# Moving the first expert tile ahead of the logits' turn in a fused transformer kernel

### What does this kernel compute?

```python
def _ffn(x, w_shared_in, w_shared_out, w1_shared, w2, w_gate, gate_bias):
    fx = x.reshape(S, Cx)
    shared_out = _swiglu(fx @ w_shared_in) @ w_shared_out
    logits = fx @ w_gate + gate_bias
    probs = softmax(logits)
    top_val, top_idx = top_k(probs, 2)
    wdense = zeros((S, 8)).at[arange(S)[:, None], top_idx].add(top_val)
    hid = _swiglu(fx @ w1_shared)
    for e in range(8):
        routed_out = routed_out + wdense[:, e:e + 1] * (hid @ w2[e])
    return shared_out + routed_out

x = _layernorm(x + fft_convolution(x, L0_attn_t))      # taps of 512 steps
x = _layernorm(x + _ffn(x, ...L0...))
x = _layernorm(x + decaying_convolution(x, phazor))    # a recurrence over time
x = _layernorm(x + _ffn(x, ...L1...))
```

### Which lines change?

In units 3 to 14 the first of the four expert tiles of unit n comes earlier in TensorE's order. In the even ones up to 12 it stands ahead of the logits' turn; in the others it stands between the routed gate product and the routed up product of unit n+1. The squares of the convolution's rows of unit 0 are made by ScalarE at the end of slot 3, behind their means, as those of other units are, and GpSimd takes their root ahead of `turn_state` there. One transpose group ahead of the units, `channels(1, 3)`, moves from inside a transform block to behind it.

```diff
-SPLIT = 3
+EARLY_TILE = range(3, LAST)
...
-            def experts(n, between):
+            def expert_tile(n, t):
+
+                last_ = tile_rows(y_ps[n % 2], n, t)
+                if t == TILES - 1:
+                    last_.then_inc(y_ready, 1)
+
+            def first_expert_tile(n):
 
                 l = n // GROUPS
                 pe.wait_ge(centred, (l + 1) * (1 + EXPERTS))
...
                 pe.wait_ge(h_done, 2 * n + 1)
+                expert_tile(n, 0)
+
+            def other_expert_tiles(n, between):
+
                 for t in range(TILES):
-                    last_ = tile_rows(y_ps[n % 2], n, t)
-                    if t == TILES - 1:
-                        last_.then_inc(y_ready, 1)
+                    if t:
+                        expert_tile(n, t)
                     for act_between in between.get(t, ()):
                         act_between()
...
                     if 0 <= n - 2 < GROUPS:
                         channels(2, n - 2)
+                    if n in EARLY_TILE and n - 1 in ROUTE_SLOT:
+                        first_expert_tile(n)
                     if n - 1 in ROUTE_SLOT:
                         turn_logits(ROUTES_OF[ROUTE_SLOT[n - 1]][0])
                     if 2 <= n + 1 < UNITS:
-                        hidden_routed(n + 1)
+                        routed_gate(n + 1)
+                        if n in EARLY_TILE and n - 1 not in ROUTE_SLOT:
+                            first_expert_tile(n)
+                        routed_up(n + 1)
...
-                    experts(n, between)
+                    if n not in EARLY_TILE:
+                        first_expert_tile(n)
+                    other_expert_tiles(n, between)
...
                 channels(1, 2)
                 logits(0)
-                channels(1, 3)
 
             transform_block(1, "f", 4, second_turns)
+            channels(1, 3)
             turn_logits(0)
...
                         means3(n - 4)
-                    if n in (SPLIT + 1, LATE + 1):
                         squares3(n - 4)
...
                     means3(n - 3)
-                    if n != SPLIT:
-                        squares3(n - 3)
+                    squares3(n - 3)
...
-                if n == SPLIT:
-                    turn_state(n - 2)
-                    root3(n - 3)
-                    return
```

### Where does the old version spend its time?

One profiled execution on the slowest core, in us unless ns is written; L12 is line 12 of the kernel. 1 busy time (PEld: TensorE's weight loads), 2 busy tenths in 40 slices (PEclk: granted clock), 3 DMA queues, 4 the chain that ended last, 5 costly groups with the idle time before them and its releaser, 6 DMA issues.

```text
span 275.6 us, 5375 instructions
## 1 busy us (share of the span) xinstructions
PE 268.0 (97%) x1819; PEld 223.7 (81%) x1819; DVE 222.8 (81%) x479; ACT 172.4 (63%) x611; POOL 161.7 (59%) x238
## 2 busy tenths in 40 slices
PE   8999999999999999998999999999999999999993
PEld 8999888686779685967787879797969696977993
DVE  4999999999976959899968999689968575965812
ACT  2439467657538879676947795689667766441332
POOL 4989966694899774755794679557963120110112
PEclk9999999999999999999999999999999999999999
DMA  6980000006994000950094049105910692089102
GB/s 218 398 236 21 1 2 0 0 2 208 419 427 178 0 2 5 371 240 1 8 416 194 2 147 421 49 0 194 419 45 0 225 393 76 8 372 313 40 4 72
DMA packets 15162, 42.23 MB, mean 153 GB/s; under 512 B 1824, under 2 KB 9632, under 8 KB 11296
## 3 DMA queue, kind: packets, MB, share of 16 engines
q1 hardware_dynamic: 14848, 41.83, 39.7%
q10 hardware_dynamic: 288, 0.07, 0.1%
HBM read 39.53 MB, written 2.36 MB: 152 GB/s over the span
## 4 chain that ended last, share of the span: by engine, by line
PE 35%; issue 29%; POOL 27%; DVE 5%; ACT 2%; POOLq 0%; DVEq 0%
PE ps L547 14%; PE ps L680 6%; POOL rs L1278 5%; POOL rs L1299 4%; POOL second L1318 4%; POOL second L1319 4%; POOL second L1323 3%; POOL second L1311 3%; PE ps L622 3%; PE ps L557 3%; PE ps L754 3%; POOL second L1312 2%; PE ps L504 2%; DVE second L1731 2%; PE ps L575 1%
## 5 line engine op out<-in xcount | busy, mean ns | idle before, releaser
L680 PE MATMUL ps<-w_out,third 128*128 128x128 f32 x704 | 89.1, 275 | 0.0
L680 PEld LDWEIGHTS ps<-w_out,third 128*128 128x128 f32 x704 | 83.8, 192 | 0.0
L1681 DVE TENSOR_TENSOR third<-ps,first 128x512 f32<-128x512 f32 x88 | 54.2, 682 | 3.6 <-DMA first<-gates 3.3
L919 ACT ACTIVATE first<-ps 128x512 f32<-128x512 f32 x32 | 19.2, 600 | 21.7 <-PE ps L622 12.4
L1274 POOL TENSOR_TENSOR ve<-ssq,eps 128x4 f32<-128x4 f32 x15 | 3.0, 200 | 50.1 <-ACT xy L951 49.9
L622 PE MATMUL ps<-xT,w_sin 128*128 128x512 f32 (+1 forms) x76 | 31.1, 533 | 0.0
L680 PE MATMUL ps<-w_out,second 128*128 128x128 f32 x192 | 26.7, 275 | 0.0
L676 PEld LDWEIGHTS ps<-w_out,first 128*128 128x128 f32 x128 | 20.5, 191 | 6.7 <-issue 6.7
L676 PE MATMUL ps<-w_out,first 128*128 128x128 f32 x128 | 24.7, 275 | 0.0
L680 PEld LDWEIGHTS ps<-w_out,second 128*128 128x128 f32 x192 | 24.0, 192 | 0.0
L959 ACT ACTIVATE xy<-ps,rs 128x128 f32<-128x128 f32 x60 | 17.1, 371 | 9.4 <-POOL rs L1278 9.4
(11 more groups left out here) (252 smaller groups left out, 609.6 us busy)
## 6 DMA issues: line engine op xcount, KB each, us to landing
first<-gates SPq DMA_DIRECT2D x30, 1024.0 KB, 8.7
first<-gates SPq DMA_DIRECT2D x4, 512.0 KB, 5.2
out<-xy SPq DMA_DIRECT2D x7, 256.0 KB, 4.2
xy<-in_L_attn_x SPq DMA_DIRECT2D x2, 512.0 KB, 6.7
w_out<-in_L_ffn_w SPq DMA_DIRECT2D x2, 512.0 KB
third<-in_inv SPq DMA_DIRECT2D x1, 896.0 KB, 8.1
xy<-in_L_attn_x SPq DMA_DIRECT2D x2, 384.0 KB, 7.4
third<-in_fwd SPq DMA_DIRECT2D x2, 256.0 KB, 4.5
```

Source lines behind the costliest of these rows:

```text
L680: last_ = mm(target[:, at], hs[(EXPERTS * n + e) % 16][:, at], w_out[l][:, 1 + e], start=False, stop=(e == EXPERTS - 1))
L919: run(sil[kind], gate_ps[:], ACT.Silu).then_inc(silu_done, 1)
L1681: tt(hs[(EXPERTS * n + e) % 16], rows[:], wbc[n % 2][:, e], MUL).then_inc(scaled, 1)
```

### What were the times without the change?

| | |
|---|---|
| median of 3 runs | 277.86 us (276.91 to 278.5) |
| profiled execution, its own time | 277.53 us |
| its span in the trace | 275.6 us |
| TensorE busy, matmuls | 268.0 us (97%) |
| VectorE busy | 222.8 us (81%) |
| ScalarE busy | 172.4 us (63%) |
| GpSimd busy | 161.7 us (59%) |
| TensorE's granted clock | 0.999 |

### What happened to the run time?

Run time went up by 1.8%.

The changed kernel takes 282.79 us (median of 4 runs, 282.14 to 283.37) against 277.51 us before; the ratio is 1.0177, with a 95% interval of 1.0155 to 1.0198. Timed again beside later runs it took 282.8 us, ratio 1.0158 (1.0137 to 1.0179). So about 5 us are lost, and in the profiled executions 4.7 us (span 275.6 to 280.3).

What follows compares the result with a forecast made beforehand. The prediction took TensorE to set the pace, with a chain from the logits' turn leaving little slack; losses of 2.0 + 2.0 + 0.9 + 0.3 us, less some tenths, made 3 to 5 us: 281.6 us, range 278.9 to 283.8.

Steps and rivals of the forecast that it cites:

- TensorE sets the pace and no more than about 1.9 us can be won: Where the change acts, TensorE is 97% busy; no work is removed, so its waits and small gaps cap the gain.
- Slack of 0.6 us at the gates' turn: Unit 6: gates come 6.2 us after the logits' turn, the gate turn 6.83 us after it, leaving 0.6 us.
- a wait of about 1.4 us there for the gates: Unit 6, one tile gone from between: TensorE arrives 4.8 us after the logits' turn and waits about 1.4 us.
- The whole 2.0 us is lost in units 6 and 7, and in 8 and 9: If the 13.1 us from logits' turn to next routed gate product stays, each pair loses the moved tile's 2.0 us.
- 0.9 us in unit 10 and 0.3 in unit 12: Unit 10 has room for the gates but not the normalisations, losing about 0.9 us; unit 12 loses about 0.3 us.
- Units 4 and 5 pay for the tile by the two waits that go: Earlier convolution squares and roots remove waits of 1.1 us (line 584, unit 4) and 0.6 us (routed gate product, unit 5).
- The tile in the odd units costs nothing: In odd units the moved tile stands between two products and costs nothing.
- The four terms, 2.0, 2.0, 0.9 and 0.3: Losses in us forecast for units 6 and 7, units 8 and 9, unit 10 and unit 12.
- where the silu comes sooner: Discount of some tenths of a us taken off the summed losses, for places with an earlier silu.
- The late transpose group: The late transpose of batch 1's second group was to change a few tenths of a us either way.
- The way to the other side: Gates' chain shortens by itself, TensorE finds the gates ready, only the two waits go: 276.3 us; no separate chance given.

### Why was the prediction right, and where its sum was short?

**The main cause.** In units 6, 8, 10 and 12, and in unit 4 too, one expert tile of TensorE now stands ahead of the transpose (turn) of the logits and of the routed gate product right behind it, and these two start the chain that paces this unit and the next. (Unit 6 is here the slot of that number in TensorE's order.) With that tile put back in the even units alone, the kernel takes 277.35 us instead of 282.8; with it put back in the odd units alone, 283.29 us. The chain runs from the turn of the logits through silu, table load, exponentials, routing, row scaling and the convolution's squares to the silu that releases the routed gate product of the odd slot behind it. From the turn to that product it is 13.1 us (151.21 to 164.35 before, 152.59 to 165.68 after). Before, that was also what TensorE needed for its own work in between: the silu ended at 164.30, and the product started at 164.35 without a listed wait. Moving 2.0 us of that work ahead of the turn does not shorten the chain; the turn comes 2.0 us later in its unit, and the wait for the chain takes the place of the tile.

Which of the two starts the chain is read from the trace after: ScalarE idled 2.49 us until the routed gate product was there, silu and table load followed, and the exponentials started at 155.78, though VectorE had the shifted logits ready at 153.49. So there the product binds first, and not the turn. No run put the tile between the two. Further on, two branches meet at ScalarE's means at 161.17: VectorE's, by the gates and the row scaling, ends at 161.14, and ScalarE's own, by GpSimd's root and the copy of the gates, at 161.15. By that trace, shortening one of them alone would gain next to nothing; no run tried it.

**TensorE sets the pace and no more than about 1.9 us can be won.** Nothing speaks against it. Without the tile in the even units the rest of the change makes the kernel 0.2% faster (ratio 0.9979, 0.9969 to 0.999); no run reached the 1.9 us.

**Slack of 0.6 us at the gates' turn, and a wait of about 1.4 us there for the gates.** The size is right: from the turn of the logits to that of the gates TensorE took 6.25 us (152.59 to 158.84) in unit 6, where its own work takes 4.8. The place is not: most of it, 0.88 us as listed, is waited for the normalisations, ahead of the transposes before the gates' turn, and only 0.20 us for the gates. The normalisations end 4.8 us behind the turn, and with the tile gone from between, TensorE's own work brings it to the transposes after 3.9 us; the prediction weighed only the gates there.

**The whole 2.0 us is lost in units 6 and 7, and in 8 and 9,** as the distance from the logits' turn to the next routed gate product stays. Right: 1.95 us each. The trace alone could not tell this from a sum of local waits, since those at the transposes might have been kept as gains once avoided. With the transposes and the gates' turn moved behind the third tile they were avoided, and the wait ahead of the routed gate product grew from 0.36 to 1.89 us. With only the first five of the tile's nine products ahead of the turn, 1.11 us, the pair lost 1.06 us.

**0.9 us in unit 10 and 0.3 in unit 12.** Right: measured 1.08 and 0.32 us. In unit 10 the wait at the transposes is a local one: with them moved behind the third tile, units 10 and 11 fell from 26.52 to 25.54 us, so there the chain ahead of the next routed gate product has room.

**Units 4 and 5 pay for the tile by the two waits that go.** The sum is right, 28.79 to 28.76 us. The waits did not go, though; they became 0.88 us and 0.36 us, those of every other even unit and the unit behind it, where they had been 1.1 and 0.6. The old ones came from the late squares, the new ones from the late turn. Part of the balance is owed to the earlier squares: with the convolution's squares and root of unit 0 put back to their old place the kernel took 283.95 us instead of 282.8, 0.7 us of it in units 4 and 5.

**The tile in the odd units costs nothing.** Right in the changed kernel, and in unit 3 it gained up to 0.5 us, which the prediction did not have: with the tile put back in the odd units, units 2 and 3 took 28.63 us, with it moved 28.14. It is not free by itself, though. With the tile put back in the even units alone, units 10 and 11 took 0.4 us more than before, as the odd unit's tile delays the routed up product, VectorE waits 2.11 us for it, and by ScalarE this reaches the next turn of the logits. So of the two placements the odd one has a small price that the even one hides.

**The size.** The four terms, 2.0, 2.0, 0.9 and 0.3, give 5.2 us; the prediction took some tenths off, "where the silu comes sooner", and more in its central value, 281.6 us. That is the mis-sized term. The silu comes no sooner relative to the turn (13.09 us against 13.14), and the measured terms add up to 5.3 us. What was given back, 0.7 us, came in units 2 and 3, for which the prediction had no term, so that its discount was in part right by luck. The late transpose group, "a few tenths either way", left at most 0.13 us: that much later the shared gate product of unit 2's slot starts. Measured was 282.79 us, 5.3 us above the kernel before (4.6 us in a second timing), where the prediction's central value meant a loss of about 4.

**The way to the other side,** a chain that shortens because ScalarE and VectorE are ahead when the turn comes, did not come about. Each link waits for the one before it: the silu waits for a product behind the turn (ScalarE idles 2.49 us for it in unit 6 after), and the exponentials wait for silu and table load. The Trainium skill, "PSUM — Partial Sum Buffer", section "Engine vs sequencer instructions", says that ScalarE's and VectorE's queues are strictly first in, first out, and that matmuls run in program order. The traces agree: no step of the chain overtook another, and in unit 6 of every kernel that was run it is 13.1 to 13.2 us from the turn to the routed gate product.

### What carries over to other kernels?

On an engine that is always busy, the order of its work still matters: for each instruction that starts a chain on other engines, read the distance to the instruction that needs the chain's result, and compare it with the chain's own length. Work moved ahead of the starter comes out of that distance and is lost as soon as no slack is left, here 1.06 us for 1.11 moved and 1.95 us for 2.0. The starter need not be the instruction that gives the chain its name: here the routed gate product behind the logits' turn was the later one of the two that ScalarE needed. A local wait that can be avoided by reordering proves nothing about the total, as the same chain may be met again further on: follow it to its last consumer before counting the gain.

### What did the runs show of the hardware that was not expected?

A wait of 1.89 us on TensorE could cost more than itself. In the kernel with the transposes and the gates' turn moved behind the third tile, two of three such waits in one execution were followed by about 3.6 us at a granted clock of 0.53 and 0.56, and the expert tile behind them took 3.63 us instead of 2.0; the third was followed by none. Waits of 0.9 and 1.1 us in the other traces were followed by a granted clock of 1.00, and so was one of 1.74 us in the kernel with the convolution's squares and root put back. So a stretch with waits of 1.89 us had a time that varied between executions: the run of 282.21 us had a granted clock of 1.00 over the whole kernel, and the three of 284.7 to 285.2 us had 0.986 or 0.987.

A table load on ScalarE took 1.28 us, and the activation behind it started 0.02 us later (154.48, then 155.78), with the silu ahead of the load ending at 154.47. The Trainium skill, "ScalarE: Activation LUTs", section "What ACT_TABLE_LOAD costs", gives about 1283 ns for the load, with which the trace agrees, and another 1380 ns of drain, which does not appear in it: the whole switch takes 1.3 us here (154.47 to 155.78), and by the measurement that is its price in the chain.
